# First and third expert layers: the routing placed ahead of the two-part split of the tokens, and the turned gates given a place of their own

## The chip, the cores and the metric

The kernel runs on one core of a Trainium2 chip. A core has a matrix engine (TensorE, PE in the rows, with its weight loads as PEld), a vector engine (VectorE, DVE), a scalar engine (ScalarE, ACT), a general engine (GpSimd, POOL) and a queue that issues transfers (SyncE, SP). Each engine works through its own list of instructions in order and waits on semaphores where it needs another engine's result. The metric is the device time of one execution in microseconds (us), the median of a few runs.

## The reference, cut to what matters

A block of four layers, each an attention and a feed-forward part, works on 16 sequences of 128 tokens with 128 features. Three of the feed-forward parts are mixtures of experts. The first (called `l0m` in the kernel) and the third (`l2m`) matter here:

```
# l0m: 31 routed experts, the best 3 of each token, one shared expert
shared = gelu(an @ sh_w1 + sh_b1) @ sh_w2 + sh_b2
logits = an @ router_w + router_b
aff = softmax(logits); topv, topi = top_k(aff, 3)
gates = sum(one_hot(topi) * topv)
h = gelu(einsum('bsd,edh->besh', an, re_w1) + re_b1)
routed = einsum('bse,besh,ehd->bsd', gates, h, re_w2) + einsum('bse,ed->bsd', gates, re_b2)
return shared + routed + an + attn_out

# l2m: 32 experts, the best 4, each with room for 128 tokens in order of place
scores = sigmoid(X @ gate_w.T); idx = top_k(scores + bias, 4)
w = scores[idx] / sum(scores[idx]); pos = place of the token in its expert's queue
ye = (silu(xe @ W1) * (xe @ W3)) @ W2        # kept only where pos < 128
out = sum of ye * w over the 4 + (silu(X @ sw1.T) * (X @ sw3.T)) @ sw2.T
```

The second mixture (`l1m`, 8 experts, best 2) has its operations in the same order before and after.

## The kernel before, in words

Every expert is computed for every token, and its hidden values are multiplied by the gate of that expert and token, which is zero for tokens that did not choose it. The 2048 tokens stand turned (features on the partitions) in `YT`, in four chunks of 512. One step is one chunk of one set of weights: `l0m` has 32 sets (the shared expert first, which needs no gate), `l2m` has 17 (two experts of 64 hidden values each in a set, the shared one first).

**The split.** Both operands of the large products are kept in a type with fewer bits (`fp32r` in the rows). To keep accuracy the tokens are split in two parts, high and low: `split_stream` runs `two_parts` for each chunk on VectorE, three instructions of 128x512 (mask the bits, L1819; copy the high part, L1825; subtract it, L1826), twelve in all. `prepare` does the same for one set of weights (128x128 in `l0m`; two casts, L1894 and L1895, in `l2m`). TensorE may start a product when `y_split` and `w_split` say so; `w_split` of set 0 comes after all four chunks.

**The routing.** TensorE turns the tokens (L1363) and multiplies them with the router's weights (L1379). VectorE makes the gates: `softmax_gates` in `l0m` (L1857 to L1849), a list of its own in `l2m` (L2028 to L2052). It ends with the table `GATES` and the signal `.gates`.

**The turned gates.** On `.gates` TensorE turns them (`turn_gates`, L1417), ScalarE copies them to `GT` (L1013), SyncE stores `GT` to memory (L622) and loads each row back, spread over 128 partitions, to `gate_rows` (L597, L601). The gated multiplication of set 1 on VectorE (L1911, `l0m`) or GpSimd (L893, `l2m`) waits for the first of these. `GT` is a part of `YT`, so it can be written only after the tokens are split.

**GpSimd in `l0m`.** It waits for the same signal `.gates` (`residual`, L774) and then runs twelve additions and multiplications of 128x512 one after the other (L778, L779, L781), which form the residual in `X`. `l2m` has no such list: there GpSimd waits for the first hidden values.

**The order by hand.** On VectorE: tokens normalised, `split_stream`, `prepare` of set 0, gates, then `experts`, whose first act in step 0 of `l0m` is `prepare` of set 1. On TensorE: router, `begin` (products of steps 0 and 1), `stream(20)` (20 idle products that only keep the engine busy), `turn_gates`, then the steps. In each step TensorE makes the product of the step two ahead (L1407) and then adds the present step's hidden values times the second weights to the sum (`sums`, L1436; in set 1 of `l0m` another one for the biases, L1439). On ScalarE: the gates are copied inside step 1, after two activations.

Of the kernel before, what the change touches and what calls it, by code (L numbers as in the profile page):

```python
# [16 lines left out]
P = 128  # L17
B = 16
BANK = 512
# [88 lines left out]
def build(nc, a, out):  # L108
    ctx = ExitStack()
    with ctx:  # L110
# [52 lines left out]
        held_turned = [work[:, BANK * s + 4096:BANK * s + 4096 + BANK] for s in range(4)]  # L163
        GT = YT[0:32, :]
        U3 = work[:, :].rearrange("p (m t) -> p m t", m=3)
# [357 lines left out]
        def _(sp):  # L523
# [53 lines left out]
            def expert_loads(M, first, beside=None):  # L577
# [39 lines left out]
                for g in range(CHUNKS):  # L617
                    r, k = front_use(n, M["front"] + g)
                    sp.wait_ge(f_drained[r], k + 1)
                    if g % 2:  # L620
                        cols = slice(512 * g - 512, 512 * g + 512)
                        sp.dma_start(gates_out[n][:, cols], GT[0:M["gates"], cols]).then_inc(gates_stored[g // 2], 16)  # L622

# [281 lines left out]
        def _(act):  # L905
# [87 lines left out]
            def experts(M):  # L993
                n, H = M["name"], M["halves"]

                def step_of(i, s, c, h):
                    q = step_no(M, i, s, c, h)
                    at = (c * H + h) % 4
                    act.wait_ge(hid_made, q + 1)
                    if M["gated"]:  # L1000

                        act.wait_ge(h_made, q - 3 - CHUNKS)
                        act.activation(act_sb[at][:, :], hid_bank[(c * H + h) % 2][:, :], ACT.Silu).then_inc(acted, 1)  # L1003
                    else:
                        if not set_is(M, i, s, 0):
                            act.wait_ge(sum_done, q - 3)
                        act.activation(hT[at][:, :], hid_bank[at][:, :], ACT.Gelu,  # L1007
                                       bias=wslot(M, s)[:, 2 * P:2 * P + 1]).then_inc(acted, 1)
                    if set_is(M, i, s, 0) and c * H + h == 1:
                        for g in range(CHUNKS):  # L1010
                            r, k = front_use(n, M["front"] + g)
                            act.wait_ge(f_full[r], k + 1)
                            act.activation(GT[0:M["gates"], BANK * g:BANK * g + BANK], f_bank[r][0:M["gates"], :], ACT.Copy)\  # L1013
                                .then_inc(f_drained[r], 1)

                    if set_is(M, i, s, -1):
                        take(c * H + h - 2)

                def take(at):

                    c = at // H
                    if 0 <= at and at % H == H - 1:
                        act.wait_ge(sum_done, last_step(M) - CHUNKS * H + 1 + at + 1)
                        act.activation(YT[:, BANK * c:BANK * c + BANK], sum_bank[c][:, :], ACT.Copy).then_inc(carried, 1)

                sets(act, M, step_of)
                for at in (CHUNKS * H - 2, CHUNKS * H - 1):
                    take(at)
# [147 lines left out]
        def _(pe_):  # L1176
# [205 lines left out]
            def experts(M):  # L1382
# [27 lines left out]
                def turn_gates():  # L1410
# [11 lines left out]
                    for g in range(CHUNKS if n == "l1m" else 0):  # L1422
                        pe_.matmul(sum_bank[g][:, :], ident[0:E, 0:1].to_broadcast([E, P]), GT[0:E, BANK * g:BANK * g + BANK], start=True, stop=True).then_inc(spread, 1)

                def sums(i, s, c, h):
# [12 lines left out]
                    if n == "l0m" and set_is(M, i, s, 1):  # L1438
                        pe_.matmul(sum_bank[c][:, :], B2[:, :], GT[0:32, BANK * c:BANK * c + BANK], start=False, stop=False)  # L1439

# [24 lines left out]
                def run():  # L1465
                    turn_gates()
                    sets(pe_, M, step_of)

                return begin, run

# [24 lines left out]
            router("l0m", RW[:, 0:31])  # L1495
            begin, run_all = experts(EXPERTS[0])
            begin()
            stream(20)
            run_all()
# [5 lines left out]
            router("l1m", RW[:, 31:39])  # L1505
            begin, run_all = experts(EXPERTS[1])
            begin()
            stream(12)
            run_all()

# [30 lines left out]
            router("l2m", RW[:, 39:71])  # L1541
            begin, run_all = experts(EXPERTS[2])
            begin()
            stream(20)
# [4 lines left out]
            pe_.matmul(bk[:, :], ones_sq, run[0][:, :, :].rearrange("p b e -> p (b e)"), start=False, stop=True).then_inc(full, 1)  # L1549

            run_all()

# [109 lines left out]
        def _(dve):  # L1662
# [337 lines left out]

            normalise("l0m", AO, False, [3])
            split_stream("l0m")
            prepare(EXPERTS[0], 0, 0)
            softmax_gates("l0m", 31, 3, RB[:, :], False)
            experts(EXPERTS[0])
# [17 lines left out]
            normalise("l2m", X, True)  # L2023
            split_stream("l2m")
            prepare(EXPERTS[2], 0, 0)

            dve.wait_ge(step("l2m.router_read"), 1)
# [23 lines left out]

            dve.tensor_tensor(GATES[:, :, 0:32], lg[:, :, 0:32], ex[:, :, 0:32], ALU.mult).then_inc(step("l2m.gates"), 1)  # L2052
            add, measured = experts(EXPERTS[2])

# [285 lines left out]
```

## Time and profile before

| | |
|---|---|
| three runs | 1496.97, 1500.58, 1503.1 us (median 1500.58) |
| the profiled execution | 1494.25 us, its span 1492.5 us, mean granted TensorE clock 0.947 |
| busy share of the span | PE 86%, DVE 63%, ACT 50%, POOL 31% |
| chain that ended last | PE 60%, ACT 15%, DVE 12%, issue 7% |
| largest group of instructions | products of the expert layers, L1407, 1040 of them, 392.8 us |
| first expert layer | its large products from 455.7 us on |
| third expert layer | its large products from 1211.7 us on |

The time outside the span is 1.75 us. The profile is of one execution, which was quicker than all three timed runs; a sum of changes is made on its time and then set on the median.

### The profile page before, as it was taken

Reading aid. Unit: us, or ns where it says so; the run is one execution under the profiler, and the core shown is the slowest. Engines: PE = TensorE matmul, PEld = TensorE weight load, DVE = VectorE, ACT = ScalarE, POOL = GpSimd, SP = SyncE. Lnnn points to the kernel's source line nnn. Section 1 sums busy time; section 2 is a strip of 40 time slices with the busy share of each in tenths; the row PEclk is TensorE's granted clock in tenths of the full one; section 3 lists DMA queues with packets and bytes.
Section 4 is the critical chain, followed back from the end, with each engine's and each line's share of the span. In section 5 each row is a group of like instructions: output and inputs, shape, how many; then the busy total and the mean of one; then the engine's idle time right before and its main releaser. Section 6 shows DMA issues by size and latency. Waiting matters only on the chain.

```text
span 1492.5 us, 29515 instructions
## 1 busy us (share of the span) xinstructions
PE 1282.8 (86%) x9665; PEld 927.7 (62%) x9708; DVE 945.7 (63%) x2176; ACT 746.5 (50%) x2141; POOL 460.7 (31%) x513
## 2 busy tenths in 40 slices
PE   3888789999988999997989899979996979997814
PEld 2667657777764666656777677765664656666503
DVE  2666366766667555566667566675667786556576
ACT  3667145655653444445777577743221323335573
POOL 6600166666655000023221433212004006772100
PEclk9999699999999999999999999989998979999967
DMA  7000000000002555530000000002221027550001
GB/s 270 8 9 20 1 1 1 0 0 0 1 1 96 178 191 188 191 136 22 1 0 1 2 1 0 0 2 69 90 79 46 16 73 188 158 147 1 1 0 29
DMA packets 37063, 82.76 MB, mean 55 GB/s; under 512 B 4946, under 2 KB 18290, under 8 KB 36868
## 3 DMA queue, kind: packets, MB, share of 16 engines
q1 hardware_dynamic: 36996, 81.89, 17.5%
q8 instruction: 39, 0.64, 0.2%
q14 instruction: 28, 0.23, 0.0%
HBM read 80.22 MB, written 1.64 MB: 55 GB/s over the span
## 4 chain that ended last, share of the span: by engine, by line
PE 60%; ACT 15%; DVE 12%; issue 7%; POOL 2%; DMA 1%; ACTq 0%; DVEq 0%; SPq 0%; POOLq 0%
PE score_bank L1407 15%; ACT h_all L918 10%; PE f_bank L1436 7%; PE f_bank L1200 5%; PE score_bank L1278 5%; PE turn_bank L1294 4%; PE turn_bank L1436 3%; PE out_bank L1436 3%; PE out_bank L1334 3%; PE out_bank L1303 2%; PE score_bank L1269 2%; PE out_bank L1343 1%; PE f_bank L1228 1%; DVE work L1735 1%; PE f_bank L1221 1%
## 5 line engine op out<-in xcount | busy, mean ns | idle before, releaser
L1407 PE MATMUL score_bank<-parts 128*128 128x512 f32 x1040 | 392.8, 500 | 7.1 <-DVE parts L1826 5.7
L918 ACT ACTIVATE h_all<-score_bank,top_score 128x128 f32<-128x128 f32 x896 | 282.3, 402 | 115.0 <-DVE top_score L1723 115.0
L1407 PEld LDWEIGHTS score_bank<-parts 128*128 128x128 f32 x1040 | 200.6, 194 | 157.5 <-issue 114.1
L1723 DVE TENSOR_REDUCE top_score<-score_bank 128x4 f32<-128x512 f32 x224 | 143.0, 681 | 138.7 <-PE score_bank L1278 138.7
L1436 PE MATMUL f_bank<-h_all,wset 128*128 128x512 f32 x260 | 136.7, 608 | 14.2 <-DVE h_all L1923 12.2
L1007 ACT ACTIVATE h_all<-score_bank,wset 128x512 f32<-128x512 f32 x128 | 87.8, 687 | 116.3 <-PE score_bank L1407 116.2
L1911 DVE TENSOR_TENSOR h_all<-work,h_all 128x512 f32<-128x512 f32 x124 | 91.3, 738 | 85.9 <-ACT h_all L1007 80.6
L1294 PE MATMUL turn_bank<-CF,h_all 128*128 128x128 f32 x512 | 83.3, 286 | 42.4 <-DVE work L1735 22.6
L698 POOL TENSOR_TENSOR small<-small,half_neg 128x4 f32<-128x4 f32 (+2 forms) x24 | 37.2, 1551 | 263.0 <-DVE small L1696 128.2
L1294 PEld LDWEIGHTS turn_bank<-CF,h_all 128*128 128x128 f32 x512 | 56.0, 143 | 68.8 <-ACT h_all L918 23.1
L1003 ACT ACTIVATE rope_c<-score_bank 128x512 f32<-128x512 f32 x66 | 39.5, 598 | 106.2 <-PE score_bank L1407 93.1
L918 ACT ACTIVATION_READ_ACCUMULATOR h_all<-score_bank,top_score 128x1 f32 x384 | 91.7, 239 | 0.0
L1278 PEld LDWEIGHTS score_bank<-work 32*128 32x128 f32 (+1 forms) x2304 | 77.0, 186 | 22.5 <-issue 21.0
L1278 PE MATMUL score_bank<-work 32*128 32x128 f32 (+1 forms) x2304 | 89.2, 280 | 1.9 <-issue 1.2
L723 POOL TENSOR_TENSOR h_all<-h_all,prob_rec 128x512 f32<-128x512 f32 x64 | 66.5, 1049 | 73.9 <-DVE prob_rec L1727 73.9
L1003 ACT ACTIVATE shifted<-score_bank 128x512 f32<-128x512 f32 x66 | 39.3, 597 | 94.6 <-PE score_bank L1407 84.6
L1923 DVE TENSOR_TENSOR h_all<-score_bank,shifted 128x512 f32<-128x512 f32 x66 | 45.6, 691 | 41.8 <-POOL shifted L893 33.6
L1200 PE MATMUL f_bank<-yT,big 128*128 128x128 f32 x512 | 68.7, 285 | 1.4 <-ACT yT L960 1.4
L1436 PE MATMUL out_bank<-h_all,wset 128*128 128x512 f32 x130 | 66.2, 592 | 1.1 <-DVE h_all L1911 1.1
L1436 PE MATMUL turn_bank<-h_all,wset 128*128 128x512 f32 x130 | 66.7, 594 | 0.0
L1436 PEld LDWEIGHTS f_bank<-h_all,wset 128*128 128x128 f32 x260 | 49.3, 192 | 27.7 <-DVE h_all L1923 13.5
L1200 PEld LDWEIGHTS f_bank<-yT,big 128*128 128x128 f32 x512 | 63.1, 198 | 4.7 <-issue 3.1
(393 smaller groups left out, 2611.0 us busy)
## 6 DMA issues: line engine op xcount, KB each, us to landing
work<-gates_l0m SPq DMA_DIRECT2D x62, 512.0 KB, 3.7
W0X<-gates_l2m SPq DMA_DIRECT2D x32, 256.0 KB, 3.8
CTX<-gates_l2m SPq DMA_DIRECT2D x32, 256.0 KB, 3.8
wset<-in_l0m SPq DMA_DIRECT2D x32, 128.5 KB, 3.5
W0X<-gates_l1m SPq DMA_DIRECT2D x8, 512.0 KB, 3.5
wset<-in_l1m SPq DMA_DIRECT2D x8, 384.0 KB, 3.1
CTX<-gates_l1m SPq DMA_DIRECT2D x6, 512.0 KB, 3.5
big<-in_w0f SPq DMA_DIRECT2D x4, 512.0 KB, 8.0
```

The source lines that it names most:

```text
L723: pool.tensor_tensor(probs4, probs4, wide(prob_rec[c][:, :], HEADS, P), ALU.mult).then_inc(normed, 1)
L918: last = act.activation(held[c][:, P * m:P * m + P], score_bank[c][:, P * m:P * m + P], ACT.Exp, bias=top_score[c][:, m:m + 1], **sums)
L1003: act.activation(act_sb[at][:, :], hid_bank[(c * H + h) % 2][:, :], ACT.Silu).then_inc(acted, 1)
L1007: act.activation(hT[at][:, :], hid_bank[at][:, :], ACT.Gelu, bias=wslot(M, s)[:, 2 * P:2 * P + 1]).then_inc(acted, 1)
L1200: last = pe_.matmul(bk[:, cols + P * q:cols + P * q + P], w[:, P * (m + q):P * (m + q) + P], x[:, :], start=True, stop=True)
L1278: last = pe_.matmul(banks[c][:, P * m:P * m + P], qT[slot][rows * c:rows * c + rows, at:at + P], kT[slot][rows * c:rows * c + rows, kat:ka ...
L1294: last = pe_.transpose(turn_dest(L, u)[:, P * m:P * m + P], held[unit_slot(L, u, s)][:, P * m:P * m + P], ident)
L1407: last = pe_.matmul(bk[:, :], wt[s % 2][:, col:col + P], y[:, x], start=(part == 0), stop=(part == len(parts_of) - 1))
L1436: pe_.matmul(sum_bank[c][:, :], wslot(M, s)[:, at:at + P] if n != "l2m" else wset[s][:, at:at + P], hT[(c * H + h) % 4][:, :], start=first ...
L1723: dve.tensor_reduce(top_score[c][:, :], split(score_bank[c][:, :], HEADS), AX_X, ALU.max, negate=True)\
L1911: dve.tensor_tensor(tile_at[:, :], by, tile_at[:, :], ALU.mult).then_inc(gated if M["gated"] else h_made, 1)
L1923: dve.tensor_tensor(hT[at % 4][:, :], hid_bank[2 + at % 2][:, :], act_sb[at % 4][:, :], ALU.mult).then_inc(h_made, 1)
```

## The change

On VectorE, in `l0m` and `l2m`, the whole list that makes the gates now stands ahead of `split_stream` and `prepare`. On TensorE the turned gates come ahead of `begin`, and eight idle products stand between them. On ScalarE the copies of the turned gates come ahead of the first activation. `GT` of these two layers lies in `work`. GpSimd's and SyncE's lists keep their order.

```diff
-        GT = YT[0:32, :]
+        GT = {"l0m": work[0:32, 0:2048], "l1m": YT[0:32, :], "l2m": work[0:32, 4096:6144]}
...
-                    if set_is(M, i, s, 0) and c * H + h == 1:
-                        for g in range(CHUNKS):
-                            r, k = front_use(n, M["front"] + g)
-                            act.wait_ge(f_full[r], k + 1)
-                            act.activation(GT[0:M["gates"], BANK * g:BANK * g + BANK], f_bank[r][0:M["gates"], :], ACT.Copy)\
-                                .then_inc(f_drained[r], 1)
+                    if n == "l1m" and set_is(M, i, s, 0) and c * H + h == 1:
+                        gates_turned()
...
+                if n != "l1m":
+
+                    gates_turned()
                 sets(act, M, step_of)
...
                 def run():
-                    turn_gates()
                     sets(pe_, M, step_of)
...
-            begin, run_all = experts(EXPERTS[0])
+            turn_gates, begin, run_all = experts(EXPERTS[0])
+            stream(20)
+            turn_gates()
+            stream(8)
             begin()
-            stream(20)
             run_all()
...
-            begin, run_all = experts(EXPERTS[2])
-            begin()
+            turn_gates, begin, run_all = experts(EXPERTS[2])
             stream(20)
...
+            turn_gates()
+            stream(8)
+            begin()
             run_all()
...
             normalise("l0m", AO, False, [3])
+            softmax_gates("l0m", 31, 3, RB[:, :], False)
             split_stream("l0m")
             prepare(EXPERTS[0], 0, 0)
-            softmax_gates("l0m", 31, 3, RB[:, :], False)
             experts(EXPERTS[0])
...
             normalise("l2m", X, True)
-            split_stream("l2m")
-            prepare(EXPERTS[2], 0, 0)
-
             dve.wait_ge(step("l2m.router_read"), 1)
...
             dve.tensor_tensor(GATES[:, :, 0:32], lg[:, :, 0:32], ex[:, :, 0:32], ALU.mult).then_inc(step("l2m.gates"), 1)
+            split_stream("l2m")
+            prepare(EXPERTS[2], 0, 0)
```

VectorE at the start of the first expert layer, before: from the last normalised tokens to the gates (`Y` normalised tokens, `rope_a` and `rope_b` room for the high part, `lg` the logits):

```order
L1712 TENSOR_SCALAR Y<-AO,small 128x128 x4
L1819 TENSOR_SCALAR rope_a<-YT 128x512
L1825 CAST parts<-rope_a 128x512
L1826 TENSOR_TENSOR parts<-YT,rope_a 128x512
...
L1825 CAST parts<-rope_b 128x128
L1826 TENSOR_TENSOR parts<-wset,rope_b 128x128
L1857 TENSOR_TENSOR lg<-score_bank,RB 128x16x31
...
L1849 TENSOR_TENSOR GATES<-ex,small 128x16x31
L1819 TENSOR_SCALAR rope_b<-wset 128x128
```

VectorE at the same place in the changed kernel (its lines are 11 higher):

```order
L1723 TENSOR_SCALAR Y<-AO,small 128x128 x4
L1868 TENSOR_TENSOR lg<-score_bank,RB 128x16x31
...
L1860 TENSOR_TENSOR GATES<-ex,small 128x16x31
L1830 TENSOR_SCALAR rope_a<-YT 128x512
L1836 CAST parts<-rope_a 128x512
L1837 TENSOR_TENSOR parts<-YT,rope_a 128x512
...
L1837 TENSOR_TENSOR parts<-wset,rope_b 128x128
L1830 TENSOR_SCALAR rope_b<-wset 128x128
```

The fifteen instructions of the split and of set 0's weights stood before the logits; now they stand behind `GATES`, and so behind the signal on which GpSimd starts its residual. The third layer has the same shift on VectorE.

TensorE at the same place, before:

```order
L1379 MATMUL score_bank<-RW,YT 128x31 x8
L1407 MATMUL score_bank<-parts 128x512 x6
L1357 MATMUL turn_bank<-CB 128x512 x20
L1417 MATMUL f_bank<-CF,GATES 32x128 x16
L1407 MATMUL score_bank<-parts 128x512 x3
L1436 MATMUL f_bank<-h_all,wset 128x512
```

And in the changed kernel (its lines are 7 higher):

```order
L1386 MATMUL score_bank<-RW,YT 128x31 x8
L1364 MATMUL turn_bank<-CB 128x512 x20
L1424 MATMUL f_bank<-CF,GATES 32x128 x16
L1364 MATMUL turn_bank<-CB 128x512 x8
L1414 MATMUL score_bank<-parts 128x512 x9
L1443 MATMUL f_bank<-h_all,wset 128x512
```

The six products that stood ahead of the turned gates now stand behind them, next to the three of step 2, and no useful product lies in front of the wait for the gates.

## Rows read from the trace of the kernel before

**Rows 1.** Stretches of time: length, busy us of each engine, granted clock, transfers

```profile
core 0: us, PE busy (x) PEld busy (x) DVE busy (x) ACT busy (x) POOL busy (x), PEclk, DMA share, GB/s
456.00:459.00 3.00, 2.79 (x7) 1.83 (x9) 2.67 (x20) 0.00 (x0) 0.00 (x0) 0.53 0.01 3
520.00:600.00 80.00, 80.00 (x259) 48.48 (x258) 43.06 (x91) 35.13 (x52) 0.00 (x0) 1.00 0.57 187
...
1208.00:1212.00 4.00, 4.00 (x21) 4.00 (x20) 2.68 (x7) 1.93 (x3) 0.00 (x0) 0.50 0.00 0
```

**Rows 2.** Timeline of TensorE, first expert layer: start, length, operation, [idle before, releaser]

```profile
451.91 1.08 PE L1379 MATMUL score_bank<-RW,YT 128*128 128x31 f32 x8
455.74 2.92 PE L1407 MATMUL score_bank<-parts 128*128 128x512 f32 x6 [2.75 <-DVE parts L1826]
...
467.48 0.94 PE L1407 MATMUL score_bank<-parts 128*128 128x512 f32 x3 [0.72 <-ACT YT L1013]
468.25 1.02 PE L1436 MATMUL f_bank<-h_all,wset 128*128 128x512 f32 x2
...
477.65 1.13 PE L1436 MATMUL f_bank<-h_all,wset 128*128 128x512 f32 x2 [0.21 <-DVE h_all L1911]
...
486.16 1.02 PE L1436 MATMUL f_bank<-h_all,wset 128*128 128x512 f32 x2
```

**Rows 3.** Timeline, VectorE's split and gates, first expert layer

```profile
449.41 0.42 DVE L1819 TENSOR_SCALAR rope_a<-YT 128x512 int32<-128x512 int32 x1
...
450.20 0.69 DVE L1826 TENSOR_TENSOR parts<-YT,rope_a 128x512 fp32r<-128x512 f32 x1
...
450.81 0.42 DVE L1819 TENSOR_SCALAR rope_a<-YT 128x512 int32<-128x512 int32 x1
...
455.60 0.67 DVE L1857 TENSOR_TENSOR lg<-score_bank,RB 128x496 f32<-128x496 f32 x1
...
463.53 0.68 DVE L1849 TENSOR_TENSOR GATES<-ex,small 128x496 f32<-128x496 f32 x1
```

**Rows 4.** Timeline of GpSimd, first expert layer, residual

```profile
464.34 1.27 POOL L778 TENSOR_TENSOR Y<-Y,ROWS 128x512 f32<-128x512 f32 x1 [15.76 <-DVEq L1878]
465.69 1.26 POOL L779 TENSOR_TENSOR X<-X,AO 128x512 f32<-128x512 f32 x1
...
477.13 1.59 POOL L778 TENSOR_TENSOR Y<-Y,ROWS 128x512 f32<-128x512 f32 x1
...
480.48 1.60 POOL L781 TENSOR_TENSOR X<-X,Y 128x512 f32<-128x512 f32 x1
```

**Rows 5.** Timeline of VectorE, first expert layer, beside that residual

```profile
464.35 1.34 DVE L1819 TENSOR_SCALAR rope_b<-wset 128x128 int32<-128x128 int32 x1
...
466.95 0.28 DVE L1826 TENSOR_TENSOR parts<-wset,rope_b 128x128 fp32r<-128x128 f32 x1
472.46 0.69 DVE L1911 TENSOR_TENSOR h_all<-work,h_all 128x512 f32<-128x512 f32 x1 [5.23 <-DMA work<-gates_l0m]
...
475.84 5.11 DVE L1911 TENSOR_TENSOR h_all<-work,h_all 128x512 f32<-128x512 f32 x3
...
483.07 0.40 DVE L1826 TENSOR_TENSOR parts<-wset,rope_b 128x128 fp32r<-128x128 f32 x1
```

**Rows 6.** Timeline of VectorE, third expert layer

```profile
1210.87 0.29 DVE L1895 CAST parts<-wraw 128x256 fp32r<-128x256 bf16 x1
...
1212.58 0.69 DVE L2028 TENSOR_TENSOR ex<-lg,LB 128x512 f32<-128x512 f32 x1 [1.43 <-ACT lg L1071]
...
1225.77 0.69 DVE L2052 TENSOR_TENSOR GATES<-lg,ex 128x512 f32<-128x512 f32 x1 [0.15 <-DVE ex L2049]
```

**Rows 7.** Timeline of TensorE, third expert layer

```profile
1211.72 3.76 PE L1407 MATMUL score_bank<-parts 128*128 128x512 f32 x8
...
1231.13 1.02 PE L1436 MATMUL f_bank<-h_all,wset 128*128 128x512 f32 x2
...
1246.34 1.02 PE L1436 MATMUL f_bank<-h_all,wset 128*128 128x512 f32 x2
...
1248.12 1.02 PE L1436 MATMUL f_bank<-h_all,wset 128*128 128x512 f32 x2
```

More of the change, by code:

```diff
@@ L621, in expert_loads @@
                         cols = slice(512 * g - 512, 512 * g + 512)
-                        sp.dma_start(gates_out[n][:, cols], GT[0:M["gates"], cols]).then_inc(gates_stored[g // 2], 16)
+                        sp.dma_start(gates_out[n][:, cols], GT[n][0:M["gates"], cols]).then_inc(gates_stored[g // 2], 16)
                 def one(i, s):
@@ L1024, in take, with gates_turned @@
                         act.activation(YT[:, BANK * c:BANK * c + BANK], sum_bank[c][:, :], ACT.Copy).then_inc(carried, 1)
+                def gates_turned():
+                    for g in range(CHUNKS):
+                        r, k = front_use(n, M["front"] + g)
+                        act.wait_ge(f_full[r], k + 1)
+                        act.activation(GT[n][0:M["gates"], BANK * g:BANK * g + BANK], f_bank[r][0:M["gates"], :], ACT.Copy)\
+                            .then_inc(f_drained[r], 1)
+                if n != "l1m":
+                    gates_turned()
                 sets(act, M, step_of)
@@ L1422, in turn_gates @@
                     for g in range(CHUNKS if n == "l1m" else 0):
-                        pe_.matmul(sum_bank[g][:, :], ident[0:E, 0:1].to_broadcast([E, P]), GT[0:E, BANK * g:BANK * g + BANK], start=True, stop=True).then_inc(spread, 1)
+                        pe_.matmul(sum_bank[g][:, :], ident[0:E, 0:1].to_broadcast([E, P]), GT[n][0:E, BANK * g:BANK * g + BANK], start=True, stop=True).then_inc(spread, 1)
                 def sums(i, s, c, h):
@@ L1438, in sums @@
                     if n == "l0m" and set_is(M, i, s, 1):
-                        pe_.matmul(sum_bank[c][:, :], B2[:, :], GT[0:32, BANK * c:BANK * c + BANK], start=False, stop=False)
+                        pe_.matmul(sum_bank[c][:, :], B2[:, :], GT[n][0:32, BANK * c:BANK * c + BANK], start=False, stop=False)
                 def turn_back(c):
@@ L1465, in run @@
                 def run():
-                    turn_gates()
                     sets(pe_, M, step_of)
-                return begin, run
+                return turn_gates, begin, run
             pe_.wait_ge(in_c, 16 * 4)
@@ L1505, in _ @@
             router("l1m", RW[:, 31:39])
-            begin, run_all = experts(EXPERTS[1])
+            turn_gates, begin, run_all = experts(EXPERTS[1])
             begin()
             stream(12)
+            turn_gates()
             run_all()
@@ L1549, in _ @@
             pe_.matmul(bk[:, :], ones_sq, run[0][:, :, :].rearrange("p b e -> p (b e)"), start=False, stop=True).then_inc(full, 1)
+            turn_gates()
+            stream(8)
+            begin()
             run_all()
```

## The prediction

> **What bounds the kernel now.** I read the stretches of time first, then TensorE's timeline where each of the two layers starts, then the timelines of the engines for which it waits. In the middle of the first expert layer TensorE is busy in 80.00 of 80.00 us at the full clock of 2.4 GHz [rows 1]. So whatever delays its first sum is not caught up later: it shifts all that follows. What has to be found is one time per layer, the start of the sum of step 0. It is 468.25 us in the first layer [rows 2] and 1231.13 us in the third [rows 7]. The second expert layer keeps its order and gets nothing.
>
> In the first layer TensorE ends the router at 452.99 and waits 2.75 us for VectorE's split before its six products [rows 2]. VectorE splits from 449.41 on, 1.40 us a chunk, and starts with the logits at 455.60 [rows 3]. The gates are there at 463.53 + 0.68 = 464.21. Then VectorE idles 5.23 us for the gate rows coming back from memory, until 472.46 [rows 5]. That wait invites the change. But TensorE does not wait with it: from 467.48 it works through steps 0 to 3, which need no gate, and at step 5 it waits 0.21 us for a gated value [rows 2]. The round trip of the gates is covered.
>
> **First layer, part by part.**
>
> Routing earlier: the logits can start when the router ends, at about 453.1 instead of 455.60, and the list behind them is the same, so the gates come 2.5 us earlier, at 461.7. Rows that come back from memory 2.5 us earlier are worth at most the 0.21 us just named.
>
> The split behind the gates: by itself four chunks of 1.40 us and about 0.7 us for the weights, 6.3 us. TensorE's large products can't start before its end, and the work that covered the gates' round trip is now behind it.
>
> What runs beside it decides its price. GpSimd starts its twelve residual operations on the gates' signal, and they take 1.27 us each, 1.35 us from start to start (464.34 to 465.69) [rows 4]. VectorE's instructions beside them stretch. The masking of a 128x128 piece took 1.34 us at 464.35 and ended as GpSimd's operation did [rows 5], while a piece four times as wide takes 0.42 us when GpSimd is quiet [rows 3]. Three gated multiplications took 5.11 us, 1.70 each [rows 5], while an operation of the same form takes 0.69 [rows 3]. GpSimd pays too: 1.59 us for 1.27 at 477.13 [rows 4]. So the two take turns, one VectorE instruction to one GpSimd operation, for VectorE's mask, copy and subtraction alike.
>
> The Trainium skill, "SBUF — State Buffer", section "Who interferes with whom", gives this as a rule: VectorE and GpSimd share one pair of ports, whoever issues first holds it for the whole instruction, and the other is fully blocked; a copy, a cast or a scalar operation in its two-port mode is of this kind, and so is an instruction with two SBUF inputs against a GpSimd operation that reads. By that rule, the trace agrees (1.34 us where 0.42 would be ample), and it speaks against this change, because it puts fifteen such instructions where twelve GpSimd operations start. Without it the split would cost its bare 6.3 us.
>
> Before, these twelve operations ran beside set 1's gated multiplications and cost TensorE almost nothing. Now they run beside the split. With one turn each, twelve split instructions meet twelve GpSimd operations. A period with a subtraction is 1.68 us (from the 1.70 above, and 1.59 plus the gap). One with a mask or a copy lies between 1.35 and 1.68; they move their data in less time (0.42 against 0.69), and I take 1.45. GpSimd starts at 461.8 and ends the first operation at 463.1; eleven periods follow, eight of 1.45 and three of 1.68, 16.6 us: the twelfth ends at 479.7. Behind it stand the last subtraction and the three instructions of the weights. Before, the same tail (a 128x512 instruction and three small ones, beside GpSimd's small work) ran from the end of the last residual operation, 480.48 + 1.60 = 482.08, to 483.07 + 0.40 = 483.47, 1.39 us [rows 4, 5]. So the weights are split at 481.1.
>
> From there to the first sum: six products took 2.92 us at a clock that had fallen (0.53 of full in 456 to 459, the level of 1.2 GHz) [rows 1, 2], three more take 0.94 at full clock, and the sum started 0.77 us into them [rows 2]. TensorE will have been without products for 12 us or more, so the start is slow again: 2.92 + 0.77 = 3.7 to 4.4 us, taken as 4.0. The first sum comes at 485.1, and 485.1 - 468.25 = 16.9 us later. What comes back is the little that the residual cost set 1 before (0.21 us of wait and as much again in slightly longer steps), 0.5 us. ScalarE's copies of the gates cost nothing: they stand before its first activation, in the time in which all wait for the split. The eight idle products end before the split does. Set 1's weights are prepared right behind, with some us to spare. **First layer: +16.4 us.** Bounds: if the split ran bare, 461.7 + 6.3 = 468.0, sum at 471.9, +3.7; if GpSimd went first each time and the clock stayed down through set 0, +19.
>
> **Third layer.** There the split ended at 1210.87 + 0.29 = 1211.16, and VectorE then idled 1.43 us until the logits at 1212.58 [rows 6]. Routing therefore starts no earlier: the split was wholly covered by the router. The gates end at 1225.77 + 0.69 = 1226.46 as before [rows 6]. Behind them the split takes 5.6 us and two casts about 0.5. GpSimd is quiet here, so nothing stretches: the weights are ready at 1232.5. Then TensorE has to make ten pairs of operands' products ahead of the first sum: eight took 3.76 us at half clock [rows 7], (0.50 granted up to 1212 [rows 1]), and with two more that is 4.7 us; at full clock about 3.7. I take 4.0: the first sum at 1236.5, 5.4 us later. Before, the gates' round trip showed a little: eight steps from 1231.13 to 1246.34 took 15.2 us where the steady step (to 1248.12) is 1.78 and eight are 14.2 [rows 7]. That 1.0 us comes back, because the rows now arrive during the split. The two products in the routing may meet a lower clock, as the idle products before them end sooner; I add 0.2. **Third layer: +4.6 us**, from 3.5 to 6.
>
> **Sum.** On the profiled execution: 1494.25 + 16.4 + 4.6 = 1515.3 us. It lies 6.3 us under the median of the runs shown, so on the median 1500.58 + 21.0 = 1521.6 us, +1.4%.
>
> **The rivals.**
> - *The gate rows were the true limit.* For it: VectorE's 5.23 us of idle time until 472.46 [rows 5], the longest wait near the place. Then 2.5 us earlier gates would give 2.5 us and the split would hide in TensorE's own lead. The time would be 1498, not slower. It decides only if TensorE was held by these rows; against it stand the 0.21 us and the steps 0 to 3 without gates [rows 2]. Chance 0.07.
> - *The turns are not one to one.* The small subtraction at 466.95 took only 0.28 us beside GpSimd [rows 5]: it slipped in directly behind the copy. If the large ones do so, eight operations of GpSimd pass in the split and four are left for what follows; the weights are ready at 478.3, and the total is 1518.8. Against it: a 128x512 copy lasts past the gap of 0.08 us in which GpSimd asks. Chance 0.12.
> - *No turns in the split at all*: +3.7 and +4.6, 1508.9. For it only that no 128x512 mask was seen beside GpSimd. Chance 0.07.
> - *The clock stays low for long.* In the third layer it was still 0.50 in 1208 to 1212 with TensorE busy 4.00 of 4.00 us [rows 1]. If it did so after the long pause, set 0 and its products run at up to twice their time, some 5 us: 1526. Chance 0.04.
>
> **How the numbers follow.** The forecast has 0.70. Range 1510 to 1528: it holds the forecast with the spread of the median of runs (some 3 us either way), the partial turns and the slow clock, and leaves out the gate rows and the bare split. A measurement of this kernel can tell about 0.5%, 7.5 us, from no change. Slower by more than that: the forecast, the three other delays but for their low ends, 0.92. Within it: 0.05, faster: 0.03, both from the first rival and what I can't see.
>
> **What would show it.** In the profile after: in the first layer the three instructions of a chunk at 1.4 to 1.7 us each instead of 0.42 to 0.69, beside GpSimd's L779 to L782; the weights split near 481; TensorE idle for 12 us before its products, released by `parts`; the first sum near 485. In the third layer a split of 5.6 us behind the gates without stretching, and the first sum 5 us later than before, counted from the logits. No wait for the gate rows in either layer. I am wrong if the split in the first layer ends before 470, or if the distance from the router to the first sum is not longer than before.

## The result, and the profile after

Four runs of the changed kernel took 1518.28 to 1519.56 us, median 1518.88. Four runs of the kernel before took 1494.04 to 1503.1, median 1498.78. The ratio is 1.0142, with a 95% interval from 1.0109 to 1.0174: 20.1 us slower, where 21.0 were forecast. The profiled execution took 1519.19 us (span 1517.4, mean granted clock 0.938), 24.94 more than that of before.

The two executions did not reach the first expert layer at the same time: the router ends at 452.99 before and at 451.70 + 2.02 = 453.72 after. So distances from the router's end are compared.

TensorE's timeline of the first expert layer after the change (start, length, operation, idle time before it and what ended it), which answers to [rows 2]:

```profile
451.70 2.02 PE L1386 MATMUL score_bank<-RW,YT 128*128 128x31 f32 x16
...
481.24 4.21 PE L1414 MATMUL score_bank<-parts 128*128 128x512 f32 x9 [11.46 <-DVE parts L1837]
485.25 1.91 PE L1443 MATMUL f_bank<-h_all,wset 128*128 128x512 f32 x2
...
503.60 1.02 PE L1443 MATMUL f_bank<-h_all,wset 128*128 128x512 f32 x2
```

TensorE waits 11.46 us for `parts`, where it waited 2.75 before. The first sum comes 485.25 - 453.72 = 31.53 us behind the router, against 15.26. At the sum of step 8 (the last row; 486.16 in [rows 2]) it is 49.88 against 33.17: 16.7 us later, and on balance nothing has come back.

VectorE's timeline in the same place shows why; it answers to [rows 3, 5]:

```profile
461.48 0.68 DVE L1860 TENSOR_TENSOR GATES<-ex,small 128x496 f32<-128x496 f32 x1
462.31 1.54 DVE L1830 TENSOR_SCALAR rope_a<-YT 128x512 int32<-128x512 int32 x1
463.88 1.37 DVE L1836 CAST parts<-rope_a 128x512 fp32r<-128x512 f32 x1
465.17 1.75 DVE L1837 TENSOR_TENSOR parts<-YT,rope_a 128x512 fp32r<-128x512 f32 x1
466.84 1.48 DVE L1830 TENSOR_SCALAR rope_a<-YT 128x512 int32<-128x512 int32 x1
...
480.78 0.41 DVE L1837 TENSOR_TENSOR parts<-wset,rope_b 128x128 fp32r<-128x128 f32 x1
...
490.20 0.69 DVE L1922 TENSOR_TENSOR h_all<-work,h_all 128x512 f32<-128x512 f32 x1 [6.65 <-ACT h_all L1008]
```

Mask, copy and subtraction take 1.54, 1.37 and 1.75 us instead of 0.42, 0.43 and 0.69. From mask to mask a chunk takes 4.53 us (4.48 in the later ones) instead of 1.40. The weights are split at 481.19. The last row is the first gated multiplication: what ends its wait is ScalarE's activation, no longer the DMA that ended 5.23 us in [rows 5].

GpSimd's timeline beside it, which answers to [rows 4]:

```profile
462.30 1.26 POOL L779 TENSOR_TENSOR Y<-Y,ROWS 128x512 f32<-128x512 f32 x1 [12.99 <-DVEq L1889]
463.64 1.33 POOL L780 TENSOR_TENSOR X<-X,AO 128x512 f32<-128x512 f32 x1
465.04 1.32 POOL L782 TENSOR_TENSOR X<-X,Y 128x512 f32<-128x512 f32 x1
466.44 1.59 POOL L779 TENSOR_TENSOR Y<-Y,ROWS 128x512 f32<-128x512 f32 x1
...
478.47 1.32 POOL L782 TENSOR_TENSOR X<-X,Y 128x512 f32<-128x512 f32 x1
```

Laid beside each other the two timelines are a zip. Each VectorE instruction ends 0.3 to 0.6 us behind an operation of GpSimd (463.85 behind 463.56, 465.25 behind 464.97, 466.92 behind 466.36): it starts, waits, and does its work when that one has ended. There are twelve of each. GpSimd is slowed where it starts beside a subtraction (1.59 at 466.44).

The stretches after (length, then busy us of TensorE, its weight loads, VectorE, ScalarE and GpSimd, granted clock, DMA share, GB/s), which answer to [rows 1]:

```profile
464.00:470.00 6.00, 5.02 (x15) 1.77 (x13) 5.96 (x5) 2.46 (x3) 5.68 (x5) 0.50 0.56 160
470.00:475.00 5.00, 0.00 (x0) 0.00 (x0) 4.96 (x4) 0.00 (x0) 4.76 (x4) 0.84 0.84 282
475.00:480.00 5.00, 0.00 (x0) 0.00 (x0) 4.96 (x4) 0.00 (x0) 4.60 (x5) 0.50 0.00 2
480.00:484.00 4.00, 2.76 (x7) 2.18 (x8) 3.48 (x7) 0.69 (x1) 3.20 (x5) 0.50 0.00 2
484.00:488.00 4.00, 4.00 (x10) 2.45 (x9) 0.00 (x0) 1.46 (x3) 0.00 (x0) 0.61 0.00 0
520.00:600.00 80.00, 80.00 (x259) 48.56 (x258) 43.23 (x91) 35.09 (x52) 0.00 (x0) 1.00 0.58 192
```

The granted clock is 0.50, the 1.2 GHz level, in the stretch with the eight idle products, 0.84 in the next one, and from 475 on, with TensorE still waiting, 0.50 again. It is still there when the products begin, and is back before step 4 (the sum of step 1, at 487.72, takes 1.02 us, where that of step 0 took 1.91). From 520 on TensorE is busy in all of 80 us, as before, so nothing can be caught up.

Third layer, VectorE and then TensorE, which answer to [rows 6, 7]; the router ends at 1229.08 + 3.46 = 1232.54 (1208.45 + 3.46 = 1211.91 before):

```profile
1247.02 0.42 DVE L1830 TENSOR_SCALAR rope_a<-YT 128x512 int32<-128x512 int32 x1
1247.47 0.43 DVE L1836 CAST parts<-rope_a 128x512 fp32r<-128x512 f32 x1
1247.81 0.69 DVE L1837 TENSOR_TENSOR parts<-YT,rope_a 128x512 fp32r<-128x512 f32 x1
...
1252.75 0.29 DVE L1906 CAST parts<-wraw 128x256 fp32r<-128x256 bf16 x1
```

```profile
1229.08 3.46 PE L1386 MATMUL score_bank<-RW,YT 128*128 128x32 f32 x16
...
1251.10 3.57 PE L1364 MATMUL turn_bank<-CB 128*128 128x512 bf16 x8 [0.77 <-ACT work L1027]
1254.11 3.12 PE L1414 MATMUL score_bank<-parts 128*128 128x512 f32 x10
1257.07 1.02 PE L1443 MATMUL f_bank<-h_all,wset 128*128 128x512 f32 x2
...
1271.56 1.02 PE L1443 MATMUL f_bank<-h_all,wset 128*128 128x512 f32 x2
```

Here GpSimd does nothing, and the same three instructions take 0.42, 0.43 and 0.69 us. The weights are ready at 1253.04. The first sum comes 24.53 us behind the router against 19.22, and step 8 39.02 against 34.43: 4.6 us later. One small thing was not foreseen: the products start 1.07 us after their operands are ready, because the eight idle products ahead of them run at half clock, 3.57 us for eight.

### The profile page after: what moved, and what is told of

The parts are those of the page before. It is cut to its first block, busy times and chain, and to the rows that moved or that the text cites. A ratio compares the mean times of both kernels' runs of the same rounds, so it can differ in the third digit from the quotient of the medians.

```text
span 1517.4 us, 29547 instructions
## 1 busy us (share of the span) xinstructions
PE 1295.7 (85%) x9681; PEld 935.9 (62%) x9724; DVE 955.5 (63%) x2176; ACT 746.8 (49%) x2141; POOL 460.4 (30%) x513
## 4 chain that ended last, share of the span: by engine, by line
PE 62%; ACT 15%; DVE 13%; issue 7%; POOL 2%; DMA 1%; ACTq 0%; DVEq 0%; SPq 0%; POOLq 0%
PE score_bank L1414 16%; ACT h_all L919 10%; PE f_bank L1443 7%; PE f_bank L1207 5%; PE score_bank L1285 5%; PE turn_bank L1301 4%; PE turn_bank L1443 3%; PE out_bank L1443 3%; PE out_bank L1341 3%; PE out_bank L1310 2%; PE score_bank L1276 2%; PE out_bank L1350 1%; DVE work L1746 1%; PE f_bank L1228 1%; DVE top_score L1734 1%
## 5 line engine op out<-in xcount | busy, mean ns | idle before, releaser
L1922 DVE TENSOR_TENSOR h_all<-work,h_all 128x512 f32<-128x512 f32 x124 | 86.7, 700 | 94.0 <-ACT h_all L1008 93.8
```

What stands on the lines that cost most here:

```text
L1922: dve.tensor_tensor(tile_at[:, :], by, tile_at[:, :], ALU.mult).then_inc(gated if M["gated"] else h_made, 1)
```

## The experiments

So far three things can stand behind the first layer's loss, beside the bare split: turns of VectorE and GpSimd on a shared path to SBUF, the memory in which the tables lie (the prediction's theory), the gates' own round trip, and TensorE's slow clock. The experiments take them apart.

**One layer at a time.** Kernel e1_first_only is the changed kernel with the third layer back in its old order:

```
             turn_gates, begin, run_all = experts(EXPERTS[2])
+            begin()
             stream(20)
...
             turn_gates()
-            stream(8)
-            begin()
             run_all()
...
             normalise("l2m", X, True)
+            split_stream("l2m")
+            prepare(EXPERTS[2], 0, 0)
...
-            split_stream("l2m")
-            prepare(EXPERTS[2], 0, 0)
             add, measured = experts(EXPERTS[2])
```

and ScalarE's copies of that layer back at step 1. Kernel e2_third_only is the converse: `begin()` ahead of `stream(20)`, and `split_stream("l0m")` and `prepare` ahead of `softmax_gates` in the first layer.

> The change in the first expert layer alone; the third is put back to split, products, then gates. Theory of the turns (VectorE's split and GpSimd's residual alternate, one instruction each): 16.5 us slower than before, about 1515 us where before is 1498.8, with the first sum of the first layer some 31.5 us behind the end of the router. Rival, the two layers lose about alike, because in both the split is moved from the router's shadow to behind the gates and nothing else matters: 5 us, about 1504.

> The change in the third expert layer alone. Theory: GpSimd is quiet there, the split takes its bare 5.6 us, and 4.6 us are lost: 1503.4 us where before is 1498.8. Rival, the loss sits in the lower clock and in the longer pause of TensorE rather than in the order: then more than 8 us, over 1507.

Measured: e1 1515.04 us (6 runs) against 1498.68 (29 runs), ratio 1.0098, interval 1.0064 to 1.0131, +16.4 us. e2 1502.34 (12 runs), ratio 1.0019, interval 0.9993 to 1.0045, +3.7 us. They add up to the 20.1 of both. By the trace the first layer's step 8 in e1 is 49.91 behind the router (49.88 in the changed kernel), the third layer's in e2 38.81 (39.02). Neither layer's cost depends on the other's. The interval of e2 holds no change too, so it is the traces that show the third layer's loss (38.81 and 39.02, against 34.43 in the trace of before and 33.69 in e1, both with the old order); its time alone does not.

One thing in e2 was not expected. Its first layer keeps the order of before, apart from the place of the turned gates, and yet step 8 comes 37.56 us behind the router's end, where it was 33.17 in the trace of before. VectorE and TensorE there:

```profile
471.04 1.49 DVE L1921 TENSOR_TENSOR h_all<-work,h_all 128x512 f32<-128x512 f32 x1 [5.63 <-DMA work<-gates_l0m]
```

```profile
477.02 1.49 PE L1443 MATMUL f_bank<-h_all,wset 128*128 128x512 f32 x2 [1.36 <-DVE h_all L1921]
478.44 2.07 PE L1446 MATMUL f_bank<-work,B 32*128 32x512 f32 x2
```

The wait of 0.21 us at this step in [rows 2] is 1.36 here. In the trace of before the gated multiplication started at 472.46, just ahead of GpSimd's operation at 472.50, and took 0.69 us [rows 5]; here GpSimd's operation had been running since 470.70, and it took 1.49. Behind the wait two products of L1446 take 2.07 us, which take 1.12 at full clock: the granted clock is 0.50 from 478 to 484. From this sum to that of step 8 it is 11.72 us, where it was 8.51, so of the 4.4 us some 3.2 go with the clock and the rest with the wait. What the residual costs set 1 thus differs from execution to execution, and that may be some of the spread of the kernel before. The place of the gates alone does not bring it: kernels e4, e7 and e9 below have the same place in this layer, and from the first sum to step 8 they take 17.95, 19.47 and 18.32 us, against 22.31 in e2 and 17.91 before.

**The residual out of the split.** Kernel e3_residual_late is the changed kernel with one wait more on GpSimd:

```
                 pool.wait_ge(step(name + ".gates"), 1)
+                if name == "l0m":
+                    pool.wait_ge(w_split, 2)
```

> The changed kernel, but GpSimd's residual of the first layer waits until the weights of sets 0 and 1 are split. Theory of the turns: the split runs bare (0.42, 0.43, 0.69 us an instruction), the weights are ready 6.3 us behind the gates instead of 19, and 12 to 12.5 us come back: 1506.5 us where the changed kernel is 1518.9, still about 8 slower than before. Rival, GpSimd only happened to be there and VectorE's instructions are slow for another reason (ScalarE's copies and the transfers of the gates at the same time): nothing comes back, 1518.

Measured: 1504.42 us (12 runs), ratio 1.0031, interval 1.0009 to 1.0054. It is 5.7 above before and 14.5 under the changed kernel. VectorE, the first operation of GpSimd's residual, then TensorE (router's end 452.83):

```profile
461.42 0.43 DVE L1832 TENSOR_SCALAR rope_a<-YT 128x512 int32<-128x512 int32 x1
462.22 0.69 DVE L1839 TENSOR_TENSOR parts<-YT,rope_a 128x512 fp32r<-128x512 f32 x1
...
467.42 0.28 DVE L1839 TENSOR_TENSOR parts<-wset,rope_b 128x128 fp32r<-128x128 f32 x1
```

```profile
468.45 1.28 POOL L781 TENSOR_TENSOR Y<-Y,ROWS 128x512 f32<-128x512 f32 x1 [20.02 <-DVE parts L1839]
```

```profile
470.94 1.02 PE L1445 MATMUL f_bank<-h_all,wset 128*128 128x512 f32 x2
```

The same fifteen instructions, in the same order, are bare, and GpSimd starts only at 468.45. The weights are ready 14.87 us behind the router instead of 27.47: the turns cost 12.6 us. The first sum is at 18.11 and step 8 at 35.87, against 49.88. So the 16.7 us of the first layer are 2.7 for the bare order (35.87 less 33.17), 12.6 for the turns, and 1.4 more for TensorE's start and its set 0 behind the longer pause. Of these the 12.6 are firm. The 2.7 are less so, for step 8 of the old order lay at 33.17 in one execution and at 37.56 in another (e2); at the first sum, ahead of set 1, both have 15.26 and 15.25, and e3 is 2.85 us later. By the medians the bare order costs this layer about 2 us (5.7 less the 3.7 of e2), with an interval of 3 to 4 us either way on each. The gate rows are out as well: they come as early as in the changed kernel, no step comes earlier for it, and taking GpSimd away gives back most of the loss.

**The small parts alone.** Kernel e4_split_ahead keeps the gates' own place and ScalarE's copies ahead of the activations, and puts every split back ahead of the routing, in the first layer and likewise in the third:

```
             turn_gates, begin, run_all = experts(EXPERTS[0])
+            begin()
             stream(20)
             turn_gates()
-            stream(8)
-            begin()
...
             normalise("l0m", AO, False, [3])
-            softmax_gates("l0m", 31, 3, RB[:, :], False)
             split_stream("l0m")
             prepare(EXPERTS[0], 0, 0)
+            softmax_gates("l0m", 31, 3, RB[:, :], False)
```

> The changed kernel with VectorE's and TensorE's order put back in both layers, so that of the change only the turned gates' own place and ScalarE's copies ahead of its first two activations are left. Theory: neither costs nor gains, 1498.8 us, within 1 us of before. Rival, the copies ahead of the activations help, because the gates go to memory earlier: 0.5 to 1.5 us faster; or they hurt by delaying the first two activations: 1 us slower.

Measured: 1499.22 us (12 runs), ratio 1.0007, interval 0.9986 to 1.0029. No difference shows in the time, though a loss of up to 4 us is not excluded. In the trace there is one, of the kind that the second rival named: TensorE's first sum now waits for an activation.

```profile
464.82 1.13 PE L1443 MATMUL f_bank<-h_all,wset 128*128 128x512 f32 x2 [1.02 <-ACT h_all L1008]
```

The copies hold the first activation back by 1.02 us in the first layer (first sum at 16.38 behind the router, step 8 at 34.33, +1.2 us), and in the third the first sum comes at 21.46 and step 8 at 37.88 (+3.5). That is 4.7 us in one execution, where the medians differ by 0.5, so its size stays open. In the changed kernel this price is covered, since all wait for the split: ScalarE is done with the copies at 466.08 there, and the weights come at 481.19. The copies cost nothing there, but they are no gain by themselves.

**The turns, in a place where there were none.** If the cause is GpSimd's operations and nothing else of the first layer, they can be brought to the third. Kernel e5_third_reads is the changed kernel with twelve operations of two SBUF inputs on GpSimd behind the third layer's gates (their results are used by nothing). Kernel e6_third_memsets has twelve memsets of about the same length instead, which write but read nothing:

```
+            pool.wait_ge(step("l2m.gates"), 1)
+            for _ in range(12):
+                link(pool.tensor_tensor(Y[:, 0:4, :], Y[:, 4:8, :], Y[:, 8:12, :], ALU.subtract))
```

```
+                link(pool.memset(Y[:, 0:10, :], 0.0))
```

> The changed kernel, with twelve added GpSimd subtractions of 128x512 on a free part of the table of normalised tokens, started by the third layer's gates as the first layer's residual is (they are no part of the computation, and what they write is overwritten later). Theory of the turns: the third layer's split now stretches as the first one's does, to 1.4 to 1.75 us an instruction; the weights are ready 19 us behind the gates instead of 6.3, and the first sum comes 37 to 38 us behind the end of the router instead of 24.5: about 13 us slower than the changed kernel, 1532. Rival, the stretching in the first layer comes from something that is only there (the transfers, ScalarE's tables): the split stays at 5.6 us.

> As the kernel before it in this list, with twelve GpSimd memsets of 128x1280 (about 1.3 us each, worked out from 0.55 us for 128x544) in place of the subtractions: they write and read nothing. By the rule of the Trainium skill ('SBUF — State Buffer', 'Who interferes with whom') an instruction with two SBUF inputs does not wait for them while a mask or copy in a two-port mode does. From the runs: if the split's subtraction stays at 0.69 us and mask and copy go to about 1.4, the third layer loses some 9 us against the changed kernel; if all stay at their bare time, none; if all stretch, 13.

Measured, one run each: e5 1531.59 us (1532 expected) and e6 1523.08, where the median of before was 1496.64 and that of the changed kernel, taken earlier, 1518.88. VectorE in e5, then in e6, then GpSimd in e6, all twelve memsets and then the second one by itself:

```profile
1248.06 1.75 DVE L1841 TENSOR_TENSOR parts<-YT,rope_a 128x512 fp32r<-128x512 f32 x1
1249.73 1.48 DVE L1834 TENSOR_SCALAR rope_a<-YT 128x512 int32<-128x512 int32 x1
1251.25 1.37 DVE L1840 CAST parts<-rope_a 128x512 fp32r<-128x512 f32 x1
```

```profile
1246.10 0.67 DVE L1841 TENSOR_TENSOR parts<-YT,rope_a 128x512 fp32r<-128x512 f32 x1
1246.69 0.87 DVE L1834 TENSOR_SCALAR rope_a<-YT 128x512 int32<-128x512 int32 x1
1247.59 1.35 DVE L1840 CAST parts<-rope_a 128x512 fp32r<-128x512 f32 x1
```

```profile
1244.52 16.04 POOL L887 MEMSET Y<- 128x1280 f32 x12 [25.23 <-DVE GATES L2064]
```

```profile
1245.95 1.33 POOL L887 MEMSET Y<- 128x1280 f32 x1
```

In e5 the third layer's split takes on the numbers of the first layer (1.48, 1.37, 1.75), and lasts from 1246.31 to 1264.64, 18.3 us instead of 6.0 (1247.02 to 1253.04). Its first sum is 37.30 us behind the router instead of 24.53. In e6 the subtraction is untouched (0.67), the copy is stretched as before (1.35), and the mask takes 0.87. The mask is held like the copy, only for less long: it starts at 1246.69, in the middle of the memset that lasts from 1245.95 to 1247.28 and that ran beside the subtraction, and it ends at 1247.56, 0.28 us behind that memset, as the mask and the copy do behind GpSimd's operations in the first layer. A chunk takes 2.76 us, the split 11.4, and the first sum comes at 31.22. The split is 5.4 us longer, less than the 9 expected: with the subtraction free, a chunk meets two memsets and not three. The traces of these two kernels, with e3, show the cause, and also what matters about GpSimd's operation; the two times are of one run each and only bear them out. The Trainium skill, "SBUF — State Buffer", "Who interferes with whom", says that an instruction of VectorE with two SBUF inputs contends with one of GpSimd that reads, "not with one that only writes it", while a copy or a cast in a two-port mode contends with any; both kernels agree (subtraction and copy take 0.67 and 1.35 beside memsets, 1.75 and 1.37 beside operations that read).

**TensorE kept busy through the wait.** Kernel e8_kept_busy is the changed kernel with `stream(50)` for `stream(8)` in the first layer: fifty idle products, not eight, ahead of the large ones.

> The changed kernel with 50 idle products instead of 8 between the turned gates and the first products of the first layer, so that TensorE is busy until just before the split ends. Theory: the time at which the weights are ready doesn't move; the first nine products run at the full clock (2.8 us instead of 4.2) and the first sum comes 1.4 us earlier, some 30 us behind the end of the router; in the time 1.4 us, under what can be told. Rival, the pause costs nothing by itself: the first sum stays at 31.5.

Measured, one run: 1513.53 us, 16.9 over the median of before that was measured beside it. TensorE:

```profile
467.15 12.88 PE L1364 MATMUL turn_bank<-CB 128*128 128x512 bf16 x49 [0.77 <-ACT work L1027]
482.21 2.34 PE L1414 MATMUL score_bank<-parts 128*128 128x512 f32 x9 [2.19 <-DVE parts L1837]
484.39 1.02 PE L1443 MATMUL f_bank<-h_all,wset 128*128 128x512 f32 x2
```

The weights are ready 27.51 us behind the router (27.47 in the changed kernel), so the split is as long. But nine products take 2.34 us instead of 4.21, the first sum comes at 29.74 instead of 31.53 (1.8 us earlier, 1.4 expected), and step 4 at 35.96 instead of 38.67. The slow clock is worth 2.7 us of the 16.7. They are not to be added to the parts that e3 gave: they hold its 1.4, and 1.3 of its 2.7, for e3's start is slow as well: 3.24 us from the weights to the first sum, against 2.23 here. The 12.6 of the turns are left as they were.

**A version that might beat both.** The split was hidden behind the router except for the last chunk, for which TensorE waited 2.75 us [rows 2]. Kernel e7_last_chunk starts from the kernel before, prepares the set first, splits three chunks, routes, and splits the fourth behind the gates, in the first and the second layer:

```
+            prepare(EXPERTS[0], 0, 0)
             normalise("l0m", AO, False, [3])
-            split_stream("l0m")
-            prepare(EXPERTS[0], 0, 0)
+            split_stream("l0m", range(3))
             softmax_gates("l0m", 31, 3, RB[:, :], False)
+            split_stream("l0m", [3])
```

> A third order, made from the kernel before, for the first and the second expert layer: set 0's weights split first of all, in a gap of VectorE, then chunks 0 to 2 in the router's shadow, then the gates, and only chunk 3 behind them; the turned gates have a place of their own in both layers, TensorE's order is that of before. Theory: the logits start when the router ends, 1.9 us earlier in the first layer and 2.7 in the second, TensorE keeps its first products as cover, and chunk 3 meets only three turns with GpSimd: 4.5 us faster than before, 1494.3. Rival, chunk 3's turns (some 4.5 us) hold the product of step 3 and eat the gain: same as before or 2 us slower.

Measured: 1493.65 us (12 runs) against 1496.64 (17 runs), ratio 0.9977, interval 0.9955 to 1.0: 3.0 us faster, with an interval that just touches no change. TensorE's first sum is 14.50 us behind the router (15.26 before), but VectorE shows the turns again, in the one chunk that is left behind the gates, and the slow clock is granted at 464 to 468 (0.50):

```profile
461.42 1.54 DVE L1819 TENSOR_SCALAR rope_a<-YT 128x512 int32<-128x512 int32 x1
...
464.29 1.75 DVE L1826 TENSOR_TENSOR parts<-YT,rope_a 128x512 fp32r<-128x512 f32 x1
```

The chunk is split at 464.29 + 1.75 = 466.04. Its product is that of step 3, which starts at 467.68, so it did not wait for the turns.

Kernel e9_chunk_bare takes them away, with GpSimd's residual behind the fourth chunk in both layers:

```
                 pool.wait_ge(step(name + ".gates"), 1)
+                if name in ("l0m", "l1m"):
+                    pool.wait_ge(y_split, CHUNKS * stage_no[name] + CHUNKS)
```

> The kernel e7_last_chunk (three chunks split ahead of the routing, the fourth behind the gates, in the first and second layers), and in both layers GpSimd's residual now waits until the fourth chunk is split. Theory, turns on the SBUF between VectorE and GpSimd: the fourth chunk took 4.6 us in e7 beside the residual (1.54, 1.37, 1.75) and will take 1.4; the gates end as there, the first sum of the first layer comes 12.0 us behind the router's end or a little earlier (14.50 in e7, 15.26 in the kernel before), the second layer's first sum about 1 us earlier than in e7, where four short steps of TensorE already cover most of the split; the residual ends 3 us later beside set 1's gated values, which costs at most a wait of 1 us at step 5. Total some 3 us under e7, 6 under the kernel before: ratio 0.996. Rival: the first sum is held by the gates' products and copies, not by the chunk; then the time is that of e7, ratio 0.998, and the first sum stays at 14.5. Second rival: the later residual delays the gated values of sets 1 and 2 by as much as the split gains; then the first sum comes at 12 but step 8 still at 33 to 34 behind the router (33.17 before, 33.97 in e7).

Measured: 1493.86 us (12 runs) against 1498.17 (17 runs), ratio 0.9974, interval 0.9956 to 0.9992. It is faster than the kernel before by 4.3 us, and the only faster one here whose interval is clear of no change, if by little. But the expected 3 us over e7 did not come. VectorE's fourth chunk and TensorE's first sum:

```profile
465.78 0.68 DVE L1851 TENSOR_TENSOR GATES<-ex,small 128x496 f32<-128x496 f32 x1
...
467.41 0.68 DVE L1828 TENSOR_TENSOR parts<-YT,rope_a 128x512 fp32r<-128x512 f32 x1
```

```profile
466.57 3.52 PE L1419 MATMUL f_bank<-CF,GATES 128*32 128x128 f32 x16 [3.32 <-DVEq L1880]
470.82 0.93 PE L1409 MATMUL score_bank<-parts 128*128 128x512 f32 x3 [0.72 <-issue]
471.59 1.02 PE L1438 MATMUL f_bank<-h_all,wset 128*128 128x512 f32 x2
472.05 1.27 PE L1409 MATMUL score_bank<-parts 128*128 128x512 f32 x3
```

The chunk is bare and ends at 468.09. It is not what TensorE waits for: the products at 470.82 are those of step 2, whose chunk was split ahead of the routing, and the fourth chunk is first needed by step 3, at 472.05. What holds step 2 is the turning of the gates, 466.57 + 3.52 = 470.09, and 0.72 us more until ScalarE has copied them. In e7 the products started 4.06 us behind the gates, here 4.36. The first sum is 14.14 us behind the router, not 12.0. The first rival of the expectation is right: a single chunk hides behind the gates' turning even at three times its length. The second rival is not: step 8 comes 32.46 us behind the router (33.17 before, 33.97 in e7). The second layer did not give its 1 us either. From the start of the router's last sixteen products to the first sum it is 19.56 us there, against 18.67 in e7 and 21.69 before; in this execution two pairs of products that spread the gates took 1.49 and 1.91 us, where they took 1.02 and 1.46 in e7. By the medians and one trace of each, e7 and e9 can't be told apart.

## Why the prediction was right, and where it was off

- **The bound.** Right. The start of the first sum shifts all that follows: the shift is 16.3 us at step 0 and 16.7 at step 8 in the first layer, 5.3 and 4.6 in the third. It is carried whole: TensorE's first work of the attention behind the first layer starts at 697.06 instead of 679.60, 17.46 later, which is the 16.7 and the 0.73 by which this execution's router ended later.
- **Routing earlier gives nothing.** Right. The gates come 8.44 us behind the router instead of 11.22 (8.7 predicted, 461.7 less 452.99); no step gains by it (e3).
- **The turns.** Right in kind, and near in size. Twelve instructions met twelve operations. On the clock of its own trace GpSimd's last one ends at 479.79 (479.7 predicted) and the weights are split at 481.19 (481.1), but that match is chance: this execution was 0.73 us late at the router. Counted from there the weights come at 27.47 us, where 28.1 were predicted. The gates were 0.3 us quicker, and the eight periods with a mask or a copy took about 1.40 us each, where 1.45 had been chosen between the bounds 1.35 and 1.68; the three with a subtraction took 1.67, as taken. The rival by which the turns are not one to one is out: no 128x512 instruction slipped in. The rival without turns is what e3 had to be made for.
- **The bare split.** Put at +3.7, measured 2.7 at step 8 and 2.85 at the first sum (e3). The weights come at 14.87 us, 15.0 predicted; what was off is the products' start, 3.24 us from the weights to the first sum instead of 3.9. The eight idle products fill the pause behind a split this short, and the nine products take 2.76 us, against 4.21 in the changed kernel.
- **4.0 us from weights to first sum.** Measured 485.25 - 481.19 = 4.06. The clock did stay low (0.50 in 480 to 484) but was back within set 0, so the rival by which it stays low for long did not come.
- **0.5 us recovered in set 1.** It came: from the sum of step 4 to that of step 8 it was 11.21 us after and 11.69 before. What the sum had at nothing is the slow clock in set 0: from step 0 to step 4 it was 7.14 us after and 6.22 before, 0.9 lost. So the layer is 16.3 + 0.9 - 0.5 = 16.7, where the prediction had 16.9 - 0.5 = 16.4: the turns 0.6 us too long and the clock 0.9 too short, and the two nearly cancel. In another execution the recovery would be priced otherwise, for in e2 set 1 cost 4.4 us more than in the trace that was read.
- **Third layer, +4.6.** Measured +4.6: first sum +5.3 (5.4 predicted), of which 0.7 comes back by step 8 (1.0 predicted). The weights come 20.50 us behind the router (20.6 predicted). From there to the first sum the 4.0 taken were 4.03, by luck: the products were quick, 2.96 us to the sum (ten in 3.12, where 3.7 had been reckoned for the full clock and 4.7 for the lower one), and 1.07 us went into the wait behind the idle products, which the sum did not have. The 0.2 for a lower clock in the routing did not show.
- **The sum.** 16.7 + 4.6 = 21.3 us by the traces, 20.1 by the medians, 21.0 predicted. The interval of the medians is 16 to 26 us, so that 20.1 and 21.0 lie so near is in part luck, as are the terms that cancel. The profiled pair differs by 24.9: 0.7 of it lies ahead of the first layer, and 3.2 between the two layers, where nothing was changed (the attention stretch alone 314.46 us before and 316.65 after). Behind the third layer 0.3 us comes back. The profile of before was of a quick execution, as the prediction said.

## What to carry to other kernels

An instruction's place is also its company: before moving VectorE's work behind a signal, look at what else the same signal starts. A three-instruction chunk of 1.40 us became 4.5 us because GpSimd's residual waited for the same gates, and one wait of GpSimd gave back 14.5 of 20 us. And a wait for a DMA, as the 5.23 us in [rows 5], is worth nothing as long as the engine that sets the end is still at work that it has in store: compare that engine's own wait at the step in question.

## What was not expected of the hardware

- Two engines that both keep the shared path full take turns one to one, and stay in step: four chunks in a row took 4.53, 4.48, 4.48 and 4.47 us, in the third layer's experiment e5 too (4.48). The price goes by the number of GpSimd's operations met, not by what VectorE has to move.
- How long an instruction is held depends on where in the other's operation it starts. A mask of 128x512 took 0.87 us beside memsets, neither its bare 0.42 nor the 1.35 of a copy: the free subtraction ahead of it used up 0.7 us of the memset, and the mask waited for the rest. The gated multiplication at the same place took 0.69 us in one execution and 1.49 in another (e2).
- A pause of TensorE of 11.46 us left it at the 1.2 GHz level and cost 1.8 us by the first sum and 2.7 by step 4 (e8 against the changed kernel). Pauses of 3.2 to 3.3 us had both outcomes: full clock behind the 3.22 us in the third layer (two products in 1.13 us, 1.00 granted in 1240 to 1247), a lower one soon behind 3.31 us in e7 (0.50 in 464 to 468) and 3.32 us in e9 (sixteen products of the gates in 3.52 us, 0.67 granted in 466 to 468). In e2 the lower level came behind a pause of 1.36 us.
